# Sums ahead of side matmuls in one burst, with bursts at steps 1, 4 and 6 of eight

**Profiler page.** One profiled execution on the slowest core, in us unless ns is written; L12 is line 12 of the kernel. 1 busy time (PEld: TensorE's weight loads), 2 busy tenths in 40 slices (PEclk: granted clock), 3 DMA queues, 4 the chain that ended last, 5 costly groups with the idle time before them and its releaser, 6 DMA issues.

```text
span 2214.8 us, 64647 instructions; the slowest of 8 cores (2207.5 to 2214.8 us)
## 1 busy us (share of the span) xinstructions
PE 2010.2 (91%) x23728; PEld 815.8 (37%) x23728; DVE 881.6 (40%) x1857; ACT 2063.1 (93%) x2342; POOL 446.8 (20%) x505
## 2 busy tenths in 40 slices
PE   4859999999999999999878889989899898998977
PEld 2433334433334433344333333433234332342334
DVE  6752454334443244443222224333443323433345
ACT  5549999999999999999999999999999999999964
POOL 5853443124441134421100000000000000000000
PEclk9889999999999999999999999999999999999998
DMA  9551122021212111222651131102311113111021
GB/s 254 168 116 32 44 40 47 23 52 40 51 33 48 29 41 33 63 61 64 116 114 35 42 101 45 43 15 63 120 44 33 44 33 120 45 45 44 4 94 39
DMA packets 59665, 137.46 MB, mean 62 GB/s; under 512 B 13084, under 2 KB 34040, under 8 KB 53416
## 3 DMA queue, kind: packets, MB, share of 16 engines
q1 hardware_dynamic: 32424, 88.29, 15.4%
q0 software_dynamic: 26944, 45.04, 8.5%
HBM read 112.41 MB, written 33.46 MB: 66 GB/s over the span
## 4 chain that ended last, share of the span: by engine, by line
ACT 50%; PE 31%; issue 10%; DVE 4%; POOL 3%; DMA 2%; ACTq 1%; SPq 0%; DVEq 0%; POOLq 0%
ACT pt L1355 48%; PE psS L716 10%; PE psX L732 6%; PE psZ L749 4%; PE psP L656 3%; PE psP L762 2%; PE psP L799 1%; PE psP L787 1%; PE psP L648 1%; DMA xb<-x 1%; ACT zb L1334 1%; PE pn L799 1%; POOL Est L1436 1%; POOL Ost L1437 1%; DMA K_s<-Ost 0%
## 5 line engine op out<-in xcount | busy, mean ns | idle before, releaser
L1355 ACT ACTIVATE pt<-psS 128x1024 bf16<-128x1024 f32 x2048 | 1917.8, 1034 | 31.2 <-PE psS L716 25.9
L716 PE MATMUL psS<-Qb,Kb 64*64 64x512 bf16 x8192 | 838.6, 396 | 139.6 <-ACT pt L1355 108.8
L732 PE MATMUL psX<-pt,Vb 64*64 64x512 bf16 x4096 | 599.6, 378 | 0.2 <-ACT pt L1355 0.2
L732 PE MATMUL psY<-pt,Vb 64*64 64x512 bf16 x4096 | 593.2, 379 | 1.1 <-issue 1.1
L716 PEld LDWEIGHTS psS<-Qb,Kb 64*64 64x64 bf16 x8192 | 267.3, 103 | 843.6 <-issue 824.1
L749 PE MATMUL psZ<-pt,ones_s 128*32 128x512 bf16 x4096 | 317.4, 387 | 0.5 <-ACT pt L1355 0.5
L732 PEld LDWEIGHTS psX<-pt,Vb 64*64 64x64 bf16 x4096 | 245.4, 106 | 93.5 <-issue 10.7
L732 PEld LDWEIGHTS psY<-pt,Vb 64*64 64x64 bf16 x4096 | 223.0, 106 | 1.5 <-issue 1.5
L1485 POOL DMA_DIRECT2D attn_s<-anbuf x31 | 17.3, 559 | 756.9 <-DVE anbuf L1082 691.9
L656 PE MATMUL psP<-hT,wk_s 128*128 128x512 bf16 x432 | 125.4, 399 | 1.3 <-DVE vst L938 1.3
L1436 POOL TENSOR_TENSOR Est<-tec,tos 128x512 bf16<-128x512 f32 x47 | 61.6, 1311 | 314.2 <-DVE toc L929 313.1
(11 more groups left out here) (207 smaller groups left out, 1712.7 us busy)
## 6 DMA issues: line engine op xcount, KB each, us to landing
Kb<-K_s SPq DMA_DIRECT2D x188, 128.0 KB, 4.1
Vb<-V_s SPq DMA_DIRECT2D x23, 1024.0 KB, 5.2
xb<-x SPq DMA_DIRECT2D x32, 512.0 KB, 5.8
V_s<-vst POOLq DMA_DIRECT2D x64, 128.0 KB, 2.5
x<-x SPq DMA_DIRECT2D x16, 512.0 KB, 7.3
out<-zb POOLq DMA_DIRECT2D x12, 512.0 KB, 10.5
K_s<-Est POOLq DMA_DIRECT2D x32, 128.0 KB, 2.2
K_s<-Ost POOLq DMA_DIRECT2D x32, 128.0 KB, 2.2
```

What stands on the lines that cost most here:

```text
L716: mm = te.matmul(psS[kh * 64:kh * 64 + 64, p * 1024 + hd * 512:p * 1024 + hd * 512 + 512], Kb[ks % 3][r:r + 64, k0:k0 + 64], Qb[u % 3][m][ ...
L732: mm = te.matmul(bank[hd * 64:hd * 64 + 64, :], Vb[vs % 2][r:r + 64, j * 128 + hd * 64:j * 128 + hd * 64 + 64], pt[r:r + 64, p0 + hd * 512 ...
L1355: sc.activation(pt[:, r * 1024:r * 1024 + 1024], psS[:, p * 1024:p * 1024 + 1024], AF.Exp, scale=SCALE).then_inc(s_se, 1)
```

**Timings so far.**

| what | before |
|---|---|
| time, median of 3 | 2215.53 us |
| span of the profiled execution, slowest core | 2214.8 us (cores 2207.5 to 2214.8) |
| ScalarE busy | 2063.1 us (93%) |
| TensorE busy | 2010.2 us (91%) |
| chain that ended last, by engine | ScalarE 50%, TensorE 31%, issue 10% |
| exponentials at 500 to 900 us (side projections) | 426 in 400 us |
| exponentials at 1060 to 1200 us (nearly no side matmuls) | 152 in 140 us |
| granted clock of TensorE at 300 to 1200 us | 1.00 |

**Task.**

```python
# x: (4, 4096, 1024) f32; 32 half heads of 32, 16 value heads of 64
h = layernorm(x)
q, k = rope(h @ Wq), rope(h @ Wk);  v = h @ Wv
P = softmax(q k^T * 32**-0.5)                # for each half head
w = P[:, :, 0] - lam * P[:, :, 1]            # 16 heads
attn = w @ v;  attn = rmsnorm(attn) * g * (1 - LAMBDA_INIT)
x = x + attn @ Wo
h2 = layernorm(x)
top2 of softmax(h2 @ gate_w)                 # gives fw, fidx
e0 = silu(h2 @ w0.T + b0);  e1 = silu(h2 @ w1.T + b1)
x = x + e0*fw[:,0]*(fidx[:,0]==0) + e1*fw[:,1]*(fidx[:,1]==1)
```

**Patch.** The bursts move to steps 1, 4 and 6, with 2, 4 and 2 slices. Sums are made at steps 1 and 6 alone, ahead of the side matmuls of that step. Where such a step has no side matmuls, one value tile follows the sums. The value tiles of the other steps are at most two, or three when more than three are waiting. `multiply` can split a side matmul into four of 32 columns of weights, but `QUARTERS` is False, so whole ones are made as before. The calls of `te.matmul` in `project` (k and q), `out_proj` and `expert` go through it, in the way that the diff shows for `out_proj`.

```diff
@@ -24,8 +24,10 @@
 RING = 12
 GROUP = 4
 XB = 8
-BURSTS = (2, 4, 7)
-CUTS = (0, 3, 6, NCH)
+BURSTS = (1, 4, 6)
+CUTS = (0, 2, 6, NCH)
+SUM_STEPS = (1, 6)
+QUARTERS = False
 NORM_STEP = 25
 ROOT_STEPS = (22, 25)
 
@@ -118,7 +120,7 @@
 def burst_of(u, ls):
 
     slot, r = ls // 8, ls % 8
-    places = (3, 4, 7) if slot == 3 and norm_of(u) else BURSTS
+    places = (3, 4, 6) if slot == 3 and norm_of(u) else BURSTS
     return (slot, places.index(r)) if u < NU and r in places else (None, None)
 
 
@@ -169,15 +171,20 @@
         u, ls = i // US, i % US
         busy = part_of(u, ls)[0]
         due, group = [], None
-        if not busy and g < NTL // GROUP and i >= GROUP * g + GROUP + 1:
+        if g < NTL // GROUP and i >= GROUP * g + GROUP + 1 and (ls % 8 in SUM_STEPS or i >= NTL):
             group = g
             g += 1
-        elif not busy:
-            while k < NTL and k <= i - 2 and len(due) < 3:
-                if k % NT == 0 and k > 0 and i < k + 6:
-                    break
-                due.append(k)
-                k += 1
+        if busy:
+            most = 0
+        elif group is not None and i < NTL:
+            most = 1
+        else:
+            most = 3 if i - 1 - k > 3 else 2
+        while k < NTL and k <= i - 2 and len(due) < most:
+            if k % NT == 0 and k > 0 and i < k + 6:
+                break
+            due.append(k)
+            k += 1
         values.append(due)
         sums.append(group)
     return values, sums
@@ -630,12 +637,23 @@
     def tensor_program(te):
         te.wait_ge(s_idb, 16)
 
+        def multiply(bank, w, at, rhs, start, stop, quarters):
+
+            if not quarters:
+                return te.matmul(bank[:, :], w[:, at:at + 128], rhs, start=start, stop=stop,
+                                 skip_group_check=True)
+            for j in range(4):
+                mm = te.matmul(bank[32 * j:32 * j + 32, :], w[:, at + 32 * j:at + 32 * j + 32], rhs,
+                               start=start, stop=stop, tile_position=(0, 32 * j),
+                               skip_group_check=True)
+            return mm
+
...
-                mm = te.matmul(bank[:, :], attT[:, cc * 512 + t * 128:cc * 512 + t * 128 + 128],
-                               wo[:, cc * D + h * 512:cc * D + h * 512 + 512],
-                               start=(cc == 0), stop=(cc == NCH - 1), skip_group_check=True)
+                mm = multiply(bank, attT, cc * 512 + t * 128,
+                              wo[:, cc * D + h * 512:cc * D + h * 512 + 512],
+                              cc == 0, cc == NCH - 1, quarters)
...
-                side(label, lo, hi)
+                side(label, lo, hi, QUARTERS)
```

More of the change, by code:

```diff
@@ L636, in open_use, with project @@
             return bank_of(label)
-        def project(label, lo, hi):
+        def project(label, lo, hi, quarters=False):
             kind, q = label[0], label[1]
@@ L655, in project @@
                 for cc in range(lo, hi):
-                    mm = te.matmul(bank[:, :], w[:, cc * 256 + e * 128:cc * 256 + e * 128 + 128],
-                                   hT[:, cc * S + c * 512:cc * S + c * 512 + 512],
-                                   start=(cc == 0), stop=(cc == NCH - 1), skip_group_check=True)
+                    mm = multiply(bank, w, cc * 256 + e * 128,
+                                  hT[:, cc * S + c * 512:cc * S + c * 512 + 512],
+                                  cc == 0, cc == NCH - 1, quarters)
             if hi == NCH:
@@ L753, in sum_tiles, with out_proj @@
             mm.then_inc(s_zb, 1)
-        def out_proj(label, lo, hi):
+        def out_proj(label, lo, hi, quarters):
             _, c, t, h = label
@@ L791, in gate, with expert @@
                 mm.then_inc(s_pu, 1)
-        def expert(label, lo, hi):
+        def expert(label, lo, hi, quarters):
             _, c, e, t, h = label
@@ L798, in expert, with side @@
             for cc in range(lo, hi):
-                mm = te.matmul(bank[:, :], h2T[t][:, cc * 128:cc * 128 + 128],
-                               wT[e][:, cc * D + h * 512:cc * D + h * 512 + 512],
-                               start=(cc == 0), stop=(cc == NCH - 1), skip_group_check=True)
+                mm = multiply(bank, h2T[t], cc * 128,
+                              wT[e][:, cc * D + h * 512:cc * D + h * 512 + 512],
+                              cc == 0, cc == NCH - 1, quarters)
             if hi == NCH:
                 mm.then_inc(s_pu, 1)
-        def side(label, lo, hi):
+        def side(label, lo, hi, quarters):
             kind = label[0]
             if kind in "kqv":
-                project(label, lo, hi)
+                project(label, lo, hi, quarters)
             elif kind == "wo":
-                out_proj(label, lo, hi)
+                out_proj(label, lo, hi, quarters)
             elif kind == "t":
@@ L815, in side @@
             else:
-                expert(label, lo, hi)
+                expert(label, lo, hi, quarters)
         for i in range(NTL + US):
@@ L870, in tensor_program @@
         for label in LAST:
-            side(label, 0, NCH)
+            side(label, 0, NCH, False)
             if label[0] == "g" and label[2] < 2:
```

**After the run.** The kernel now needs 6.9% more time.

| what | before | after |
|---|---|---|
| time, median | 2215.81 us | 2373.18 us |
| ratio, 95% interval | 1 | 1.0693 (1.0664 to 1.0723) |
| profiled execution, span of the slowest core | 2214.8 us | 2368.7 us |

Some executions of every kernel here ran slower as a whole, at a lower granted clock, and the ratios leave them out. First come lines of the page of the changed kernel: busy times, the chain that ended last, and the groups of exponentials (line 1373 now) and scores (line 734).

A forecast was written before the change was run, and what follows sets the result against it. ScalarE's exponentials set the pace, delayed by TensorE's longest steps. 2216 us before plus 189 us (180 for side tiles, 9 for sums elsewhere) made 2405 us, lowered 5 us to 2400 us, range 2320 to 2440 us.

The forecast's parts named there:

- The longest step counts: TensorE steps between scores: one may last about 1.03 us; any surplus delays ScalarE's next exponential, whatever the sum of work.
- Time gained cannot be carried over: Two score buffers: scores wait for the exponential two steps back, so a short TensorE step cannot make up a long one.
- the loss in eight steps: Changed bursts: two steps with sums lose 0.41 us each, the burst of four slices 0.28 us, 1.10 us in all.
- The present loss: Eight steps before the change: exponentials start every 0.94 us instead of 0.92 us, 0.16 us lost, taken off the forecast loss.
- The turn from sums to side matmuls: TensorE's tile shape changing from 128x32 to 128x128 behind the sums: about 0.12 us for each turn.
- Sums elsewhere: 128 sum groups away from side tiles: a value tile joins, the step lasts 1.10 us, 0.07 us too long, 9 us more.
- The other side: Score slack makes longer steps free, fewer turns remove the present loss: 31 us go, 2185 us; faster was given 0.05.
- the side tiles: 192 side tiles, each costing 0.94 us more after the change: 180 us in all.
- the borders of units: Bursts at unit borders may cost less, so 5 us were taken off the summed forecast of 2405 us.

**Why the prediction was right, and which of its sizes were off.**

The main cause of the 157 us is that the change puts the eight sum matmuls and two slices of side matmuls into one step of TensorE. Such a step lasts 1.41 to 1.43 us, the next scores come too late, and the exponential behind them starts 0.25 to 0.39 us late. With the bursts left as changed and the sums moved back into steps of their own, away from side matmuls and value tiles, the kernel took 2251.8 us, 121 us less than the changed one at 2373.2; with the sums left in front and the old bursts put back it took 2421.2 us. The burst of four slices, 1.32 us, adds the third delay, 0.28 us.

**The longest step counts.** The prediction said that a step may last about 1.03 us and that the surplus is lost. Steps measured in the kernels:

| step | lasts | next exponential late by | surplus over 1.03 |
|---|---|---|---|
| three slices (before) | 1.08 to 1.10 us | 0.07 us | 0.05 to 0.07 us |
| four slices (changed kernel; the one with sums apart) | 1.32; 1.31 | 0.28; 0.31 | 0.29; 0.28 |
| sums and two slices, step 1 (changed kernel) | 1.43 | 0.39 | 0.40 |
| sums and three slices (bursts of 3, 2 and 3 slices) | 1.64 | 0.62 | 0.61 |
| sums and two slices, step 6 (changed kernel) | 1.41 | 0.25 | 0.38 |
| sums and two slices, step 7 (sums in front of the old bursts) | 1.42 | 0.51 | 0.39 |

All but the last two fit within 0.03 us. The last but one follows another long step closely (next paragraph). In the last, the late exponential waits for three semaphores, and such ones start 0.63 us after their scores instead of 0.52. The same work cut into bursts of 3, 2 and 3 slices took 62 us longer, so it is the length of single steps that costs.

**Time gained cannot be carried over.** The prediction said that time gained on TensorE in a short step cannot be carried into a long one, as there are only two score buffers. That was right in the main: TensorE's waits for exponentials rose from 108.8 to 263.4 us, by as much as the whole execution grew, while its work stayed about the same (2012 to 2014 us busy on the six cores whose traces have every matmul, 2009 to 2012 on six cores before). It was wrong for a long step that comes two steps after another. The first one delays an exponential, but the scores of the next step but one wait only for the exponential ahead of that, which was on time. They start 0.77 us before their own exponential rather than the usual 0.65, and the second long step loses less: 0.25 instead of 0.41 us. So the first mis-sized term is the loss in eight steps, forecast as 1.10 us where 0.92 was measured. With the long step ahead of it shortened by bursts of 3, 2 and 3 slices, the burst at step 6 lost its whole surplus, 0.62 us.

**The present loss.** From the forecast loss the prediction took off the one that was there before, 0.16 us in eight steps, from exponentials every 0.94 us where they could come every 0.92. Exponentials that wait for nothing follow each other by 0.90 to 0.92 us, and units 1 to 14 took 7.55 us for eight steps before, so by the mean the loss was 7.55 - 8 x 0.91 = 0.27 us. About 0.05 of it is time of ScalarE's own other instructions, and about 0.19 us come from the late exponentials at the bursts. That is the second mis-sized term, too small by 0.03 to 0.11 us as one counts: 0.92 - 0.27 = 0.65 us, not 0.94. The stages agree: 112 tiles in units 1 to 14 cost 74.3 us, 0.66 each, and the 192 tiles about 126 us instead of 180.

**The turn from sums to side matmuls.** The prediction took this change of the tile shape, 128x32 to 128x128, as 0.12 us, from four quarter matmuls ahead of whole ones. With the side matmuls split into quarters of the shape of the sums, the step fell from 1.43 to 1.31 us and the kernel by 24 us. The quarters also load narrower weights, and no run tells what of the 0.12 us is due to that. The Trainium skill, page TensorEngine Tiling (Array Packing), section Key Properties, says that a change of the tiling mode drains TensorE. The trace agrees in that each change costs about 0.12 us, also where only the columns of the tile change; a drain by itself it does not show.

**Sums elsewhere.** In the other 128 groups of sums a value tile joins them, and the prediction took 0.07 us for each, 9 us. In units 15 to 18, with 64 groups, 11.8 us were lost. Where the granted clock stayed at 1.00, 32 steps took 30.0 to 30.1 us against 29.4 to 29.7 (once 30.4) before, about 0.06 us for each of the eight groups, near the prediction. The other 8 us come mostly with a lower granted clock, which was not foreseen (last section). Besides, 36 of the 128 groups are not of this kind: they fall into 18 stretches of eight steps, in units 19 to 30, that have transposes and gate matmuls in place of a side tile, and nearly all of them stand ahead of such a burst. These stretches took 155.6 us together, 143.4 before, 12 us more where the prediction had 36 x 0.07 = 2.5.

**The other side.** The prediction's way to a faster kernel was that the longer steps cost nothing and two turns fewer remove the present loss. The longer steps did cost, TensorE waited more, and the 31 us of gain did not come.

The time came closer than its terms: the side tiles were forecast 54 us too high, and against that stand the 10 us of the transposes and gate matmuls, the 8 us of the clock and the 5 us that the prediction took off for the borders of units. That these errors partly cancel is luck.

With the sums apart the kernel was still 34 us above before: 13 us of that in units 1 to 14, where its one burst of four slices loses 0.31 us against 0.19 at the three bursts before, 7 us in units 15 to 18, with more stretches at the lower clock, and 12 us in units 19 to 30, which were not taken apart further.

**What to carry to other kernels.**

Where two engines hand work to each other through two buffers, check the longest step before the sum of the steps: the scores plus whatever stands behind them must be done before the other engine runs dry. A surplus was lost at nearly full size here, unless a long step two steps ahead had just delayed the other engine. Turns of the tile shape cost about 0.12 us each here, and fewer of them gained nothing where TensorE then waited. Spread short pieces evenly, count the records of an engine before its busy times are compared, and read the starts of the bounding engine's instructions: lateness under their overlap of 0.1 us never shows as idle time.

**What the runs showed of the hardware that was not expected.**

In units without side matmuls the granted clock of TensorE fell at borders where value tiles wait for the next half of a unit, and TensorE had four steps of scores and nothing else. The timeline of TensorE in the changed kernel (psS are scores, psZ sums):

```profile
1243.91 0.41 PE L734 MATMUL psS<-Qb,Kb 64*64 64x512 bf16 x4 [0.50 <-ACT pt L1373]
1244.83 0.64 PE L734 MATMUL psS<-Qb,Kb 64*64 64x512 bf16 x4 [0.51 <-ACT pt L1373]
1245.40 1.05 PE L767 MATMUL psZ<-pt,ones_s 128*32 128x512 bf16 x8
```

And stretches of the changed kernel: the 32 steps around the dip, the 32 steps after those, and the dip itself. The columns are start and end, length, busy time and instructions of TensorE, its weight loads, VectorE, ScalarE and GpSimd, the granted clock, and the share of DMA with GB/s.

```profile
1241.30:1272.40 31.10, 24.93 (x324) 8.83 (x320) 4.57 (x11) 29.84 (x33) 0.00 (x0) 0.95 0.09 18
1272.40:1302.50 30.10, 23.69 (x324) 8.53 (x320) 9.76 (x23) 29.89 (x35) 0.54 (x1) 1.00 0.26 63
1244.80:1247.90 3.10, 3.07 (x28) 1.03 (x32) 1.61 (x4) 2.14 (x3) 0.00 (x0) 0.50 0.02 5
```

For 3.1 us the granted clock was 0.50, the level of 1.2 GHz; a score matmul took 0.64 us instead of 0.41, and the 32 steps took 31.1 us instead of 30.1. The clock did not fall each time: 32 steps later TensorE had the same four steps of scores alone and stayed at 1.00.

Before the change the sums came after two steps of scores alone, and the slowest core ran these units at 1.00 throughout. On another core of that execution, though, the clock fell twice in them, each time behind two such steps:

```profile
1124.20:1127.40 3.20, 3.20 (x32) 1.10 (x31) 2.75 (x7) 2.20 (x3) 0.00 (x0) 0.50 0.70 220
```

Over the eight cores the clock fell 2 times in units 15 to 18 before, 39 times after the change and 41 times in the kernel with the sums apart, which has three such steps at the border looked at. So two such steps can be enough, and it came far more often after the change. That the two further steps make it more frequent is only argued, as no run took them away by themselves.

An exponential that is late starts 0.52 us after its scores when it waits for them alone, and 0.63 us after them when it waits for two more semaphores, even if those have long been reached. In the kernel with the sums in front of the old bursts this held within 0.01 us for 204 of 219 late exponentials of the first kind and for 205 of 229 of the second. Why was not tested.
